# Reordered issue in units 0 to 3 of a two-way Mamba kernel, with the text norm's root split

## The edit

The text rows are the first transfer of the SyncE queue, ahead of the first operand, and are no longer first on ScalarE's. The text norm computes the variance for its second root first, GpSimd takes the roots in two calls, and TensorE turns the normed text ahead of the `v` products. In unit 1 spreads and deltas are issued ahead of sums, decays ahead of the session of unit 2, and `raw`, `softplus`, B and C of unit 2 stand one pair later on ScalarE. GpSimd does both `u_drive` products, `finish_delta(2)` and `delta_x(2)` after its product of pair 1 of unit 1. The gate of unit 0 comes after scan 3 of unit 1 in place of scan 2. One `keep_clock` is added ahead of `project(0)`. In session 3 the two SiLUs of z come ahead of that of x, and from unit 2 on `raw_delta` and `b_rows` are issued ahead of `skip` and the sums.

```diff
--- before.py
+++ after.py
@@ -186,7 +186,7 @@
         mean_done, var_done, ve_done = sem("mean_done"), sem("squares_summed"), sem("variance_done")
         middle_done, resid_done = sem("middle_subtracted"), sem("resid_done")
         ln = sem("norm_step")
-        rooted = sem("norm_roots_done")
+        rooted, text_rooted = sem("norm_roots_done"), sem("text_root_done")
         xn_turned, xn_copied = sem("normed_turned"), sem("normed_copied")
         z_mm, z_copied, z_done = sem("gate_multiplied"), sem("gate_copied"), sem("gate_silu_done")
         conv_mm, silu_done = sem("conv_multiplied"), sem("silu_done")
@@ -273,6 +273,11 @@
             before = c - 1 if d == 0 else c + 1
             return UNITS.index((d, before)) if 0 <= before < NC else None
 
+        def gate_at(u):
+
+
+            return 3 if u == 1 else 1
+
         def last_unit(c):
             return max(k for k in range(NU) if UNITS[k][1] == c)
 
@@ -321,6 +326,7 @@
 
         @block.sync
         def _(sp):
+            sp.dma_start(resid[:, NI:NT, :], T["txt"].rearrange("p (t d) -> p t d", d=DM)).then_inc(txt_in, 16)
             sp.dma_start(front[0:FIRST_ROWS, 0:first_w], T["first"]).then_inc(x_in, 16)
 
             for i in range(8):
@@ -381,10 +387,14 @@
 
                 c = NORM_ORDER[n]
                 if n == 0:
-                    pool.wait_ge(ln, ln_at(0, 7))
+
+                    for k, steps in ((1, 6), (0, 7)):
+                        pool.wait_ge(ln, ln_at(0, steps))
+                        last = g_.tensor_tensor(stat[:, c, RSTD + k, :], stat[:, c, VE + k, :], minus_half[:, 0, :], ALU.pow)
+                        last.then_inc(rooted if k else text_rooted, 1)
                 else:
                     pool.wait_ge(ve_done, n)
-                g_.tensor_tensor(stat[:, c, RSTD:RSTD + 2, :], stat[:, c, VE:VE + 2, :], minus_half[:, :, :], ALU.pow).then_inc(rooted, 1)
+                    g_.tensor_tensor(stat[:, c, RSTD:RSTD + 2, :], stat[:, c, VE:VE + 2, :], minus_half[:, :, :], ALU.pow).then_inc(rooted, 1)
 
             def roots3(m):
                 c = FINAL_ORDER[m]
@@ -457,14 +467,17 @@
                         half_c_product(u, j)
                     if u == 0 and j == 4:
                         g_.memset(xl_t[:, :], 1.0).then_inc(ones_row, 1)
-                    if j == 3 and 0 < u < NU - 1:
+                    if j == 3 and 1 < u < NU - 1:
                         finish_delta(u + 1)
-                    if j == 4 and 0 < u < NU - 1:
+                    if j == 4 and 1 < u < NU - 1:
                         delta_x(u + 1)
                     if j == 1:
                         drive_product(u, 0)
-                    if j == (3 if u == 0 else 4) and len(pool_pairs(u)) > 1:
+                    if j == (3, 1, 4, 4, 4, 4)[u] and len(pool_pairs(u)) > 1:
                         drive_product(u, 1)
+                    if (u, j) == (1, 1):
+                        finish_delta(2)
+                        delta_x(2)
 
 
             for m, c in enumerate(FINAL_ORDER):
@@ -480,7 +493,6 @@
         @block.scalar
         def _(act):
             a = nc.scalar
-            act.dma_start(resid[:, NI:NT, :], T["txt"].rearrange("p (t d) -> p t d", d=DM)).then_inc(txt_in, 16)
             act.dma_start(packs["mix"][:, :], T["pack_mix"]).then_inc(mix_in, 16)
             act.dma_start(packs["dt"][0:RK, :], T["pack_dt"]).then_inc(dt_in, 16)
             act.dma_start(packs["ssm"][:, :], T["pack_ssm"]).then_inc(ssm_in, 16)
@@ -577,10 +589,10 @@
                 nc.scalar.preload_act_table_set("silu_and_others")
                 if u == 1:
                     silu_z(0)
-                silu_x(u, SIDE)
                 if u == 3:
                     silu_z(1)
                     silu_z(2)
+                silu_x(u, SIDE)
                 if u > 2:
                     silu_z(u)
                 nc.scalar.preload_act_table_set("natural_log_exp_and_others")
@@ -717,10 +729,10 @@
             z_copy(1)
             for u in range(1, NU):
                 for j in range(PAIRS):
+                    if pair(u, j) + 2 < NU * PAIRS:
+                        decays(pair(u, j) + 2)
                     if (u, j) == (1, 1):
                         session(2)
-                    if pair(u, j) + 2 < NU * PAIRS:
-                        decays(pair(u, j) + 2)
                     if (u, j) == (NU - 2, 5):
                         copy_out(u - 1)
                         mean_and_squares3(0)
@@ -728,18 +740,20 @@
                         middle3(0)
                     if (u, j) == (1, 0):
                         normed(1)
-                    if (u, j) == (1, 4):
+                    if (u, j) == (1, 5):
                         z_copy(2)
+                    if (u, j) == (1, 6):
                         new_resid(1)
                     if u + 1 < NU:
+
                         if j == 0 and u > 1:
                             session(u + 1)
-                        if j == 1:
+                        if j == (1 if u > 1 else 2):
                             raw(u + 1)
-                        if j == 2:
+                        if j == (2 if u > 1 else 3):
                             softplus(u + 1)
                             b_copy(u + 1)
-                        if j == 3:
+                        if j == (3 if u > 1 else 4):
                             c_copy(u + 1)
                     if (u, j) == (NU - 1, 0):
                         turned(0)
@@ -1001,14 +1015,13 @@
             for i in range(2):
                 mm(bank[2 + i][:, :], W["w_kk"], x_t[:, cols(i)]).then_inc(k_mm, 1)
                 mm(bank[i][:, :], W["w_qq"], x_t[:, cols(i)]).then_inc(q_mm, 1)
+            pe.wait_ge(mix_in, 16)
+            turn(2)
             for s in range(NI):
                 last = mm(bank[4][:, s * DM:(s + 1) * DM], x_t[:, s * P:(s + 1) * P], W["w_v"])
             last.then_inc(v_mm, 1)
-
-            pe.wait_ge(mix_in, 16)
-            turn(2)
+            prepare_delta()
             score(0)
-            prepare_delta()
             conv_x(0, Y_BANK)
             score(1)
             raw_delta(0)
@@ -1127,34 +1140,34 @@
 
             J = PAIRS
             deltas(J + 2)
+            drives(J + 3)
             turn(1)
             sums(2)
             sums(3)
-            drives(J + 3)
+            deltas(J + 3)
             sums(4)
             sums(5)
             conv_x(2, SIDE)
-
-            deltas(J + 3)
             sums(6)
             sums(7)
+
+            spreads(J + 4, J + 5)
             raw_delta(2)
-
-            spreads(J + 4, J + 5)
             skip(1)
+
+            spreads(J + 5, J + 6)
             b_rows(2)
-
-            spreads(J + 5, J + 6)
             sums(J)
             sums(J + 1)
+
+            deltas(J + 6)
             c_rows(2)
 
-            deltas(J + 6)
+            spreads(J + 7, J + 8)
             sums(J + 2)
             sums(J + 3)
             conv_z(2)
-
-            spreads(J + 7, J + 8)
+            keep_clock(J + 8)
             project(0)
             for J in range(PAIRS + 6, END):
                 u, j = divmod(J, PAIRS)
@@ -1172,16 +1185,17 @@
                         spreads(J + 2, J + 3)
                     else:
                         deltas(J + 2)
-                if j == 1:
+                if u + 1 < NU:
+                    if j == 1:
+                        raw_delta(u + 1)
+                    if j == 2:
+                        b_rows(u + 1)
+                if j == gate_at(u):
                     skip(u)
                 if J % 2 == 0 and (u, j) not in ((NU - 1, 0), (NU - 1, 4)):
                     sums(J - 2)
                     sums(J - 1)
                 if u + 1 < NU:
-                    if j == 1:
-                        raw_delta(u + 1)
-                    if j == 2:
-                        b_rows(u + 1)
                     if j == 3:
                         c_rows(u + 1)
                     if j == 4:
@@ -1305,8 +1319,8 @@
                     lambda: v.tensor_tensor(xm, x, over(st(MEAN), DM), ALU.subtract),
                     lambda: v.tensor_tensor(xn, xm, xm, ALU.mult),
                     lambda: v.tensor_reduce(st(VAR), xn, AX_X, ALU.add),
+                    lambda: v.tensor_scalar(st(VE + 1), st(VAR), (1.0 + EPS) / DM, EPS * EPS, ALU.mult, ALU.add),
                     lambda: v.tensor_scalar(st(VE), st(VAR), 1.0 / DM, EPS, ALU.mult, ALU.add),
-                    lambda: v.tensor_scalar(st(VE + 1), st(VAR), (1.0 + EPS) / DM, EPS * EPS, ALU.mult, ALU.add),
                     lambda: v.tensor_tensor(x_rms[:, c, :, :, :], twice, factor, ALU.mult),
                     lambda: v.tensor_tensor(xn, xm, over(st(RSTD), DM), ALU.mult),
                     lambda: v.scalar_tensor_tensor(x, xn, 2.0, x, ALU.mult, ALU.add),
@@ -1318,6 +1332,8 @@
                         dve.wait_ge(txt_in, 16)
                     if i == 7:
                         dve.wait_ge(rooted, n + 1)
+                    if i == 8:
```

(3 more changed lines are left out.)

## The program it belongs to

```python
h = tok(x)                                   # T=1024 tokens: out = prelu(((d_gamma * (q k^T)) v) Wo + bo)
h = concatenate([h, txt], axis=1)            # + 512 text tokens, L = 1536, width 64
h = h + attn(_layernorm(h))                  # forward and backward Mamba block
h = h + ffn(_layernorm(h))                   # top-k token routing, gelu MLP

def mamba_mixer(x, in_proj, conv_w, conv_b, x_proj, dt_w, dt_b, A_log, Dp, out_proj):
    xz = x @ in_proj.T
    xh, z = jnp.split(xz, 2, axis=-1)
    xp = jnp.pad(xh, ((0, 0), (D_CONV - 1, 0), (0, 0)))
    xc = sum((xp[:, k:k + L, :] * conv_w[:, k] for k in range(D_CONV))) + conv_b
    xc = jax.nn.silu(xc)
    x_dbl = xc @ x_proj.T
    dt, Bm, Cm = jnp.split(x_dbl, [DT_RANK, DT_RANK + D_STATE], axis=-1)
    delta = jax.nn.softplus(dt @ dt_w.T + dt_b)
    A = -jnp.exp(A_log)
    dA = jnp.exp(jnp.einsum('bld,dn->lbdn', delta, A))
    dBu = jnp.einsum('bld,bln,bld->lbdn', delta, Bm, xc)
    ...                                      # h = dA * h + dBu, step by step over L
    y = jnp.einsum('lbdn,bln->bld', hs, Cm) + xc * Dp
    y = y * jax.nn.silu(z)
    return y @ out_proj.T
```

## Where the time went without the edit

| | before |
|---|---|
| time, median of 3 runs | 243.06 us (242.66 to 243.81) |
| the profiled execution's own time | 245.15 us |
| its span, slowest core (core 7) | 243.4 us |
| span of the fastest core (core 1) | 236.8 us |
| mean granted clock, core 7 and core 1 | 0.964 and 0.987 |
| TensorE busy | 224.2 us (92%) |
| VectorE busy | 210.6 us (87%) |
| ScalarE busy | 143.6 us (59%) |
| GpSimd busy | 162.9 us (67%) |

### Profiler output for the unedited kernel

How to read it: one execution, slowest core, us unless ns; L and a number is a source line. 1 busy time by engine, 2 the same in 40 slices (tenths; PEclk the granted TensorE clock), 3 DMA queues, 4 the chain that set the end, 5 groups by cost and what they waited for, 6 DMA issues and landing times.

```text
span 243.4 us, 3304 instructions; the slowest of 8 cores (236.8 to 243.4 us)
## 1 busy us (share of the span) xinstructions
PE 224.2 (92%) x983; PEld 86.1 (35%) x983; DVE 210.6 (87%) x263; ACT 143.6 (59%) x291; POOL 162.9 (67%) x92
## 2 busy tenths in 40 slices
PE   7999889999999998997999999999989998998960
PEld 3532234224322325222343334333342252245630
DVE  2458989989996995569999999999999999798993
ACT  2257333999686954379645794559768176544610
POOL 3320046596486999676999899989998697481101
PEclk9999999999999996899999999999999799999985
DMA  6589644100344203442014430444124000000003
GB/s 139 197 210 304 188 57 59 23 0 3 39 51 55 28 4 34 47 58 35 4 22 48 58 45 3 48 57 51 20 29 49 8 3 0 0 1 4 0 0 65
DMA packets 7448, 12.43 MB, mean 51 GB/s; under 512 B 1956, under 2 KB 2212, under 8 KB 7432
## 3 DMA queue, kind: packets, MB, share of 16 engines
q1 hardware_dynamic: 6992, 11.24, 28.6%
q10 hardware_dynamic: 440, 1.00, 1.3%
HBM read 6.07 MB, written 0.39 MB: 27 GB/s over the span
## 4 chain that ended last, share of the span: by engine, by line
PE 64%; DVE 15%; ACT 7%; issue 7%; DMA 3%; POOL 1%; DVEq 0%; POOLq 0%
PE psum L792 64%; DVE states L1486 3%; DMA resid<-in_txt 3%; DVE states L1352 3%; ACT psum L622 2%; DVE states L1395 2%; DVE states L1481 1%; ACT x_sq L510 1%; PE psum L838 1%; POOL stat L387 1%; ACT resid L550 1%; POOL du L378 1%; ACT L577 1%; DVE gamma L1395 1%; DVE x_rms L1570 0%
## 5 line engine op out<-in xcount | busy, mean ns | idle before, releaser
L622 ACT ACTIVATE psum<-psum,a_neg 128x512 f32<-128x512 f32 x96 | 60.0, 660 | 34.3 <-PE psum L792 33.9
L792 PE MATMUL psum<-delta,pick 32*128 32x512 f32 x192 | 66.9, 640 | 0.5 <-DVE gamma L1395 0.4
L415 POOL TENSOR_TENSOR front<-gamma,c_all 128x1024 f32<-128x1024 f32 x24 | 56.4, 2368 | 9.2 <-DVE gamma L1395 7.3
L415 POOL TENSOR_TENSOR front<-states,c_all 128x1024 f32<-128x1024 f32 x19 | 44.7, 2365 | 15.0 <-PE psum L792 4.6
L1352 DVE TENSOR_TENSOR states<-psum,b_all 128x1024 f32<-128x1024 f32 x37 | 44.8, 1211 | 9.8 <-issue 8.8
L792 PE MATMUL psum<-du,pick 32*128 32x512 f32 x148 | 49.6, 644 | 1.9 <-POOL du L378 0.8
L1395 DVE TENSOR_TENSOR_SCAN states<-psum,states 128x512 f32<-128x512 f32 x38 | 46.0, 1250 | 1.0 <-ACT psum L622 0.9
L792 PEld LDWEIGHTS psum<-delta,pick 32*128 32x128 f32 x192 | 21.1, 185 | 35.5 <-issue 32.8
L1395 DVE TENSOR_TENSOR_SCAN gamma<-psum,gamma,states 128x512 f32<-128x512 f32 x24 | 29.1, 1267 | 0.0
L430 POOL TENSOR_TENSOR u_drive<-u_drive,b_all 128x1024 f32<-128x1024 f32 x11 | 26.0, 2361 | 0.0
L792 PE MATMUL psum<-front,ssm_weights 128*32 128x512 f32 x176 | 25.6, 624 | 0.0
(11 more groups left out here) (153 smaller groups left out, 313.4 us busy)
## 6 DMA issues: line engine op xcount, KB each, us to landing
u_drive<-du SPq DMA_DIRECT2D x22, 256.0 KB
gamma<-in_gamma_t SPq DMA_DIRECT2D x8, 512.0 KB, 10.0
ssm_weights<-in_pack_ssm ACTq DMA_DIRECT2D x1, 708.0 KB, 8.7
front<-in_first SPq DMA_DIRECT2D x1, 504.0 KB, 5.9
ffn_weights<-in_pack_ffn SPq DMA_DIRECT2D x1, 360.0 KB, 14.3
out<-x_rms SPq DMA_DIRECT2D x1, 256.0 KB, 2.7
mix_weights<-in_pack_mix ACTq DMA_DIRECT2D x1, 128.5 KB, 7.8
resid<-in_txt ACTq DMA_DIRECT2D x1, 128.0 KB, 6.7
```

Of the source, the lines that this page charges most:

```text
L415: g_.tensor_tensor(y_part(J), states_of(d, 2 * j, 2), c_all[:, u % 2, :].rearrange("p (o t) -> p o t", o=1).to_broadcast([P, 2, CH]), ALU. ...
L622: a.activation(o[:, :], o[:, :], ACT.Exp, scale=a_neg[:, n:n + 1]).then_inc(decay_done, 1)
L792: return t_.matmul(o, lhsT, rhs, start=start, stop=stop, **kw)
```

## Timing with the edit

The kernel now needs 0.59% more time.

The changed kernel takes 244.68 us (median of 19 runs), the kernel before 243.37 us in the same comparison. The ratio is 1.0059 with a 95% interval of 1.0038 to 1.008, so the change costs 0.6%.

The account below looks back on a forecast made before the run. TensorE's matmuls and VectorE's scans fill the long middle; the seam of units 1 and 2, waiting for `du`, is not full. 243.1 minus 3.5 (clock), minus 0.3: 239.3 us, range 235.5 to 243.6.

Parts of the forecast that it names:

- `du` 3 to 4 us sooner: Seam of units 1 and 2: GpSimd finishes `du` of unit 2 at about 88 us in place of 91.94.
- What that buys is partly given back: Unit 2's seam: products 10 and 11 land at about 92.5 us, summed before second spreads; extra clock-keeping pair, about 1 us.
- the clock's gain, 3.5 us: Slow cores, seam of units 1 and 2: 3.5 us, the middle between the two cases of the clock.
- up to 3 us of stall: TensorE ahead of spreads 16 and 17: late output products stall it for 3 us, in the strongest case for slower.
- most of the 6.6 us: Slow cores against core 1: won if the idle before `du` no longer drops the clock; otherwise 0 to 2 us.
- the stalled sums: Ahead of spreads 16 and 17: late products stall TensorE 3 us and the low clock lasts longer than before: 245 us.
- The start: Kernel start: text lands sooner, first operand up to 0.4 us later; gain of 0 to 0.5 us.
- The reordered SiLUs of unit 3: Unit 3: the new order of the SiLUs gives under 1 us.

## Afterwards

### Why the prediction was wrong

The prediction was 239.3 us with a range of 235.5 to 243.6, and a chance of 0.73 for faster. Measured were 244.68 us, slower by 0.6%.

**The main cause.** TensorE runs its matmuls in the order of the program. In the kernel before, the sums of output products 10 and 11 and the gate's matmuls for unit 2 (`conv_z(2)`) filled the time in which TensorE waited for `du` of unit 2. The change brings `du` 3.77 us sooner, but puts this work behind it, between the first and the second spread of `du` (those of pairs 16 and 17), and makes GpSimd do products 10 and 11 after `du`, so that TensorE waits 0.58 and 1.26 us for them there. The two spreads went from 3.63 to 9.97 us apart. On cores at full clock, counted from `du` of unit 1, the first drive of unit 2 came 2.68 us sooner and the second 2.57 us later, after VectorE had stood idle for 5.37 us. With only these two sums moved behind the second spreads the kernel took 241.1 us, 3.6 us less, and ended 1% under the kernel before. The sums still cost something there (VectorE waits 1.77 us at the next drive), and the fastest core was no faster than before (237.45 against 237.0 us): that 1% comes from the slower cores, and from 92 to 101 us all eight had a granted clock of 1.00. The Trainium skill, on the page "TensorE: Matmul & The Clock Gate", section "Step-by-step: what each phase is for", says that matmuls stay in program order and only weight loads are pulled ahead; the trace agrees, as the spreads whose `du` had been ready since 86.75 us were issued at 96.77 us.

**`du` 3 to 4 us sooner: right.** Forecast was about 88 us on a slow core; it was ready at 87.94 us on the changed kernel's slowest core (86.68 + 1.26), and 3.77 us sooner between two cores at full clock, each counted from `du` of unit 1 (3.6 to 3.9 us on the eight cores).

**"What that buys is partly given back": the step that failed.** The prediction named the late products, the sums ahead of the second spreads and the clock keeping, but put no term for them into its sum. The sum took only the clock's gain, 3.5 us, as if the slow cores would move towards a fastest core that stayed where it was. From the order of the calls and the trace of before the term could be estimated: both sums together 1.0 us, `conv_z` 1.0, the added pair of zeros 1.0, and up to 3 us of stall by the prediction's own figure, some 6 us against the 3 to 4 us of `du`. Measured, 6.34 us more between the spreads against 3.77 us, so that more was given back than `du` had brought: a loss of 2.57 us at full clock. The stall was shorter than 3 us (1.84 us), but it also splits the two sums, which then take 1.05 us each in place of 1.07 us together. The 1 us of clock keeping made no measurable difference: with that pair of zeros left out `project(0)` waits 0.89 us for ScalarE's copy instead, and the kernel took 244.76 us.

**The clock: right in direction, off in size.** Fewer cores fell in the profiled executions (3 of 8 in place of 6 from 92 to 101 us), and the mean over the runs rose from 0.977 to 0.981, yet "most of the 6.6 us" took the profiled execution of before for the usual one. Over 15 runs the slowest core of before had 241.6 us and its fastest 237.0, so 4.6 us at most were to be had, and the fastest core itself moved by 3.0 us the wrong way. Slow cores got some of their clock back and lost more to the order of the work: the slowest moved from 241.6 to 242.6 us. The prediction gave the stalled sums as the way to a slower kernel, with 245 us, within 0.4 us of what came; that the figure came so near is partly luck. For it held that this needed a longer low clock, and it doesn't: cores at full clock lost most.

**The start: not contradicted, and not shown.** 0 to 0.5 us were forecast. Between the slowest cores of the two profiles the turn of the normed text is 2.03 us sooner, TensorE starts 0.46 us later on its first operand, and 0.34 us are left at the B rows of unit 0. But the cores of one execution differ by up to 2.3 us there, and the median of the eight went from 19.9 to 20.2 us. With unit 1 and its seam put back and the start kept, the kernel took 243.04 us against 243.47, an interval that holds no change. The reordered SiLUs of unit 3 (under 1 us by the forecast) were in that kernel too, and have no measurement of their own.

**What the order of GpSimd does.** With GpSimd's old order alone put back into the changed kernel it took 246.26 us: TensorE waits 3.52 us for `du` with its filling moved away, and then has to do it all the same. All eight cores also lose their clock in that kernel, and how much of the time is due to that is not shown. So TensorE's new order needs GpSimd's, and together they still lose. GpSimd's new order with TensorE's old one was not run.

What stays open: how the 3.6 us divide between the order of the work and the clock (on core 5 of each, at full clock in the seam, the end moved by 1.8 us from the mark, the slowest core's median by 3.45 us), and whether the added clock keeping protects the clock.

### What to carry to other kernels

When a producer is made to come sooner, list what the engine that uses it did while it waited, and where that work stands now: filling that moves from ahead of a wait to behind it lands on the path of what comes next, and the win is what the producer gained, less the filling. Give every such piece its own term, between the first and the second use and not only up to the first, and look for the wait again behind the place to which a piece is moved. Judge headroom by cores at the same clock and over many executions, and not by the slowest core of one profile.

### What the runs showed of the hardware

The granted clock fell to the lower level (1.2 of 2.4 GHz) on some cores and not on others, with the same program and nearly the same waits. In the changed kernel, core 4 waited 0.77 and 1.26 us and its next four matmuls took 1.75 us; core 5 waited 0.58 and 1.26 us and they took 1.05 us. With a wait of 3.51 to 3.53 us on the eight cores (GpSimd's order put back) every core fell, to means of 0.77 to 0.97 from 84 to 92 us and 0.65 to 0.83 from 92 to 101 us. The Trainium skill, on "TensorE: Matmul & The Clock Gate", section "What's actually happening", names these two levels, set by how busy TensorE has been; the granted clocks agree (0.50 in one window of a core, 1.00 in others).

The text (128 KB) took 6.7 us to land when it was issued together with the first operand (504 KB), and 2.9 us when it was issued 0.46 us ahead of it, beside the 128.5 KB of mixer weights (4.8 to 6.9 and 2.7 to 3.3 us over the eight cores). The first operand took 6.0 us from its issue (5.9 before; 4.9 to 6.1 and 4.6 to 6.7 us over the cores), and so landed later by about its later issue on the slowest cores.

Sums of two output products that TensorE issues side by side, each on its own strips of 32 output rows, took 1.07 us together (8 matmuls); with a wait between them each took 1.05 us (4 matmuls).
